# Self-attention of 16 heads over 512 tokens: softmax with a query's scores along a row, and transposed probabilities

**Profile.** How to read it: one execution, slowest core, us unless ns; L and a number is a source line. 1 busy time by engine, 2 the same in 40 slices (tenths; PEclk the granted TensorE clock), 3 DMA queues, 4 the chain that set the end, 5 groups by cost and what they waited for, 6 DMA issues and landing times. The chain is left out here.

```text
span 4885.5 us, 88755 instructions
## 1 busy us (share of the span) xinstructions
PE 4191.7 (86%) x25541; PEld 2673.7 (55%) x25541; DVE 3488.4 (71%) x17559; ACT 2252.5 (46%) x7305; POOL 396.2 (8%) x322
## 2 busy tenths in 40 slices
PE   8999999999999998758888888888862479699879
PEld 6888888888888886523333333333331245232556
DVE  7888888888888886647677777777644569444435
ACT  4555555555555554326455555555532112233213
POOL 0000000000000000111111111111100100133100
PEclk9999999999999998869888888888875579799979
DMA  0000000000000000121222222222200001000001
GB/s 28 2 2 2 2 2 2 2 2 2 2 2 2 2 2 10 45 64 26 47 51 47 51 47 51 47 51 47 48 16 8 0 23 32 24 10 7 18 5 34
DMA packets 81174, 105.27 MB, mean 22 GB/s; under 512 B 25967, under 2 KB 74282, under 8 KB 78763
## 3 DMA queue, kind: packets, MB, share of 16 engines
q1 hardware_dynamic: 80747, 100.28, 8.5%
HBM read 69.17 MB, written 30.26 MB: 20 GB/s over the span
## 5 line engine op out<-in xcount | busy, mean ns | idle before, releaser
L287 DVE CUSTOM_DVE_ANT_0 I-219junk<-I-215encw,I-218expo,I-227rec 128x77 f32<-128x77 f32 x3072 | 941.5, 356 | 5.5
L1315 DVE TENSOR_REDUCE I-41383nmax<-ps 128x1 f32<-128x512 f32 x768 | 501.4, 684 | 225.8 <-PE ps L984 218.9
L1203 ACT ACTIVATE I-41386prob<-ps 128x512 f32<-128x512 f32 x768 | 428.6, 596 | 234.7 <-PE ps L1021 232.0
L265 ACT ACTIVATE I-217tanh_s<-ps 128x77 f32<-128x77 f32 x1024 | 241.3, 236 | 595.0 <-PE ps L245 595.0
L245 PEld LDWEIGHTS ps<-I-212hist,I-49small 128*128 128x128 f32 x2048 | 304.9, 188 | 296.9 <-DVE I-212hist L323 296.8
L245 PE MATMUL ps<-I-212hist,I-49small 128*128 128x77 f32 x2048 | 456.5, 304 | 0.1
L251 PE MATMUL ps<-I-217tanh_s,I-49small 128*128 128x77 f32 x2048 | 454.6, 304 | 0.0
L984 PE MATMUL ps<-I-41377kS,I-41376qS 96*128 96x512 bf16 x768 | 333.4, 460 | 127.2 <-DVE I-41383nmax L1315 57.7
L247 PE MATMUL ps<-I-212hist,I-216uh_h 128*128 128x128 f32 x2048 | 439.9, 296 | 0.0
L252 PE MATMUL ps<-I-212hist,I-49small 128*128 128x128 f32 x2048 | 439.8, 296 | 0.0
L273 ACT ACTIVATE I-223hh<-I-229gate_t,I-228pre,I-222rh 128x1 f32<-128x1 f32 x1024 | 395.4, 386 | 84.6
(11 more groups left out here) (511 smaller groups left out, 7463.1 us busy)
## 6 DMA issues: line engine op xcount, KB each, us to landing
I-41376qS<-parts SPq DMA_DIRECT2D x24, 768.0 KB, 7.5
parts<-I-41395room SPq DMA_DIRECT2D x36, 384.0 KB, 2.5
parts<-I-41395room SPq DMA_DIRECT2D x36, 256.0 KB, 2.2
I-41377kS<-parts SPq DMA_DIRECT2D x12, 768.0 KB, 8.0
parts<-I-41395room SPq DMA_DIRECT2D x36, 128.0 KB, 1.8
I-49small<-in_layers SPq DMA_DIRECT2D x6, 768.0 KB, 8.9
I-41376qS<-I-41385mrow SPq DMA_DIRECT2D x192, 2.0 KB
I-41376qS<-I-41392crow SPq DMA_DIRECT2D x192, 2.0 KB
```

The source lines that it names most:

```text
L287: return e.tensor_tensor_reduce(junk[:, 2 * g + b, :], encw[:, g, b, :], expo[:, b, :], inv[:, b:b + 1], rec[:, b, g:g + 1], ALU.mult, ALU ...
L1203: e.activation(prob[:, tau % 2, j, :], k.ps[:, b, :], ACT.Exp, scale=scale).then_inc(free[b], 1)
L1315: e.tensor_reduce(nmax[:, U % HG, i, j:j + 1], k.ps[:, use[0], :], AX.X, ALU.max, negate=True).then_inc(free[use[0]], 1)
```

**Timings so far.**

| what | value |
|---|---|
| median of 3 runs | 4880.37 us |
| the profiled execution's own time | 4887.3 us |
| its span | 4885.5 us |
| TensorE busy over the span | 4191.7 us, 86% |
| VectorE, ScalarE, GpSimd busy over the span | 3488.4, 2252.5, 396.2 us |
| weights of this stage asked for, first and second (L2097) | at 4194.9 and 4195.3 us |
| start of the output projection behind the stage (L642) | at 4532.5 us |
| maximum of two heads' scores, 128x1024 (L2265) | 1226 ns each |
| exponential of 128x512 (L2251) | 595 ns each |

**Reference program.**

```python
def mha(xq, ctx, wq, wk, wv, wo, bo):
    ...
    scores = jnp.einsum('bhqd,bhkd->bhqk', q, k) / math.sqrt(DH)
    attn = jax.nn.softmax(scores, axis=-1)
    out = jnp.einsum('bhqk,bhkd->bhqd', attn, v)
    out = out.transpose(0, 2, 1, 3).reshape(b, sq, INNER)
    return out @ wo + bo
...
x = mha(h1, h1, attn1_wq, attn1_wk, attn1_wv, attn1_wo, attn1_bo) + x
```

**Patch.** The function is replaced by one with 64 units in a line (16 pairs, four blocks of 128 queries each). Scores are made once, a query on a partition. VectorE takes the maximum, ScalarE's exponential has it as bias and adds the row up as it goes, VectorE inverts the sum and GpSimd multiplies the probabilities with it. TensorE then transposes them, four 128x128 blocks for each head, two units later (LAG); ScalarE copies one head's transposes from PSUM and VectorE the other's. The weighing stands six units behind the scores (PV). The loops are unrolled, the output weights are loaded in the same stage, and there are three weight buffers in place of two.

```diff
-def attention3(nc, k, srcT, keysT, keys, w_qkv, wo, bo, x):
...
+def self_attention(nc, k, srcT, w_qkv, wo, bo, x):
     NP3 = NH3 // 2
+    pairs = [(n, b) for n in range(NP3) for b in range(B)]
+    NG = len(pairs)
+    NU = NG * TPB
+    LAG = 2
+    PV = LAG + TPB
     with ExitStack() as ctx:
+        w = [sbuf(ctx, nc, f"w{u}", [P, 3, P]) for u in range(3)]
         q = [sbuf(ctx, nc, f"q{u}", [P, T]) for u in range(2)]
         kk = [sbuf(ctx, nc, f"kk{u}", [P, T]) for u in range(2)]
+        V = [sbuf(ctx, nc, f"V{u}", [P, TPB, P]) for u in range(4)]
         wos = sbuf(ctx, nc, "wos", [P, NP3, D])
+        nmax = sbuf(ctx, nc, "nmax", [P, 2, 2])
+        total = sbuf(ctx, nc, "total", [P, 3, 2])
+        inv = sbuf(ctx, nc, "inv", [P, 3, 2])
+        prob = sbuf(ctx, nc, "prob", [P, 3, 2, T])
+        turned = sbuf(ctx, nc, "turned", [P, 2, 2, TPB, T])
         oT = sbuf(ctx, nc, "oT", [P, NP3, B * T])
+        scale = 1.0 / math.sqrt(DH3)
+        with stage(nc, "wo_in load0 load1 load2 made kept scored topped raised inverted divided flipped flat0 flat1 av out") as (block, s):
+            load = (s.load0, s.load1, s.load2)
+            score_ps = lambda u: k.ps[:, 2 + 2 * (u % 2):4 + 2 * (u % 2), :]
             @block.sync
             def _(e):
+                for n in range(NP3):
+                    if n >= 3:
+                        e.wait_ge(s.made, 3 * B * (n - 2))
+                    e.dma_start(w[n % 3][:], w_qkv[n]).then_inc(load[n % 3], 16)
+                    if n == 2:
+                        e.dma_start(wos[:], wo.rearrange("(c p) n -> p c n", p=P)).then_inc(s.wo_in, 16)
+                e.wait_ge(s.wo_in, 16)
+            @block.tensor
+            def _(e):
+                def project(G, part_):
+                    n, b = pairs[G]
+                    if part_ == 0:
+                        e.wait_ge(load[n % 3], 16 * (n // 3 + 1))
+                    if 3 * G + part_:
+                        e.wait_ge(s.kept, 3 * G + part_)
+                    if part_ < 2:
+                        mm = e.matmul(k.ps[:, 0, :], w[n % 3][:, part_, :], srcT[:, b * T:(b + 1) * T], start=True, stop=True)
+                    else:
+                        for i in range(TPB):
+                            mm = e.matmul(k.ps[:, 0, i * P:(i + 1) * P], srcT[:, b * T + i * P:b * T + (i + 1) * P],
+                                          w[n % 3][:, 2, :], start=(i == 0), stop=True, skip_group_check=True)
+                    mm.then_inc(s.made, 1)
+                def score(u):
+                    G, i = divmod(u, TPB)
+                    if i == 0:
+                        e.wait_ge(s.kept, 3 * G + 2)
+                    if u >= 2:
+                        e.wait_ge(s.raised, 2 * (u - 1))
+                    for a in range(2):
+                        head = slice(DH3 * a, DH3 * (a + 1))
+                        mm = e.matmul(score_ps(u)[:, a, :], q[G % 2][head, i * P:(i + 1) * P], kk[G % 2][head, :],
+                                      start=True, stop=True)
+                    mm.then_inc(s.scored, 1)
+                def flip(u):
+                    e.wait_ge(s.divided, u + 1)
+                    for a in range(2):
+                        if u:
+                            e.wait_ge((s.flat0, s.flat1)[a], u)
+                        for c in range(TPB):
+                            mm = e.transpose(k.ps[:, 6 + a, c * P:(c + 1) * P], prob[:, u % 3, a, c * P:(c + 1) * P], k.ident)
+                        mm.then_inc(s.flipped, 1)
+                def weigh(G, c):
+                    if c == 0:
+                        e.wait_ge(s.flat1, TPB * (G + 1))
+                        e.wait_ge(s.flat0, TPB * (G + 1))
+                        e.wait_ge(s.kept, 3 * G + 3)
+                        if G:
+                            e.wait_ge(s.out, G)
+                    for a in range(2):
+                        mm = e.matmul(k.ps[DH3 * a:DH3 * a + DH3, 1, :], V[G % 4][:, c, DH3 * a:DH3 * a + DH3],
+                                      turned[:, G % 2, a, c, :], start=(c == 0), stop=(c == TPB - 1), skip_group_check=True)
+                    if c == TPB - 1:
+                        mm.then_inc(s.av, 1)
+                for part_ in range(3):
+                    project(0, part_)
+                for t in range(NU + PV):
+                    G, i = divmod(t, TPB)
+                    if t < NU:
+                        score(t)
+                    if i < 3 and G + 1 < NG:
+                        project(G + 1, i)
+                    if 0 <= t - LAG < NU:
+                        flip(t - LAG)
+                    if t >= PV:
+                        weigh(*divmod(t - PV, TPB))
+            @block.scalar
+            def _(e):
+                def keep(G, part_):
+                    e.wait_ge(s.made, 3 * G + part_ + 1)
+                    if part_ < 2:
+                        if G >= 2:
+                            e.wait_ge(s.scored, TPB * (G - 1))
+                        e.activation((q, kk)[part_][G % 2][:], k.ps[:, 0, :], ACT.Copy).then_inc(s.kept, 1)
+                    else:
+                        if G >= 4:
+                            e.wait_ge(s.av, G - 3)
+                        e.activation(V[G % 4][:].rearrange("p c d -> p (c d)"), k.ps[:, 0, :], ACT.Copy).then_inc(s.kept, 1)
+                def raise_(u):
+                    e.wait_ge(s.topped, 2 * u + 2)
+                    if u >= 3:
+                        e.wait_ge(s.flipped, 2 * (u - 2))
+                    for a in range(2):
+                        e.activation(prob[:, u % 3, a, :], score_ps(u)[:, a, :], ACT.Exp, scale=scale,
+                                     bias=nmax[:, u % 2, a:a + 1], accum_out=total[:, u % 3, a:a + 1]).then_inc(s.raised, 1)
+                def flatten(u):
+                    G, i = divmod(u, TPB)
+                    e.wait_ge(s.flipped, 2 * u + 1)
+                    if G >= 2:
+                        e.wait_ge(s.av, G - 1)
+                    e.activation(turned[:, G % 2, 0, :, i * P:(i + 1) * P], k.ps[:, 6, :].rearrange("p (c q) -> p c q", q=P),
+                                 ACT.Copy).then_inc(s.flat0, 1)
+                for part_ in range(3):
+                    keep(0, part_)
+                for t in range(NU + LAG):
+                    G, i = divmod(t, TPB)
+                    if i < 3 and G + 1 < NG:
+                        keep(G + 1, i)
+                    if t < NU:
+                        raise_(t)
+                    if t >= LAG:
+                        flatten(t - LAG)
             @block.vector
             def _(e):
+                def top(u):
+                    e.wait_ge(s.scored, u + 1)
+                    if u >= 2:
+                        e.wait_ge(s.raised, 2 * (u - 1))
+                    e.tensor_reduce(nmax[:, u % 2, :], score_ps(u), AX.X, ALU.max, negate=True).then_inc(s.topped, 1)
+                    e.wait_ge(s.topped, 2 * u + 1)
+                    e.tensor_scalar(nmax[:, u % 2, :], nmax[:, u % 2, :], scale, None, ALU.mult).then_inc(s.topped, 1)
+                def invert(u):
+                    e.wait_ge(s.raised, 2 * u + 2)
+                    if u >= 3:
+                        e.wait_ge(s.divided, u - 2)
+                    e.reciprocal(inv[:, u % 3, :], total[:, u % 3, :]).then_inc(s.inverted, 1)
+                def flatten(u):
+                    G, i = divmod(u, TPB)
+                    e.wait_ge(s.flipped, 2 * u + 2)
+                    if G >= 2:
+                        e.wait_ge(s.av, G - 1)
+                    e.tensor_copy(turned[:, G % 2, 1, :, i * P:(i + 1) * P],
+                                  k.ps[:, 7, :].rearrange("p (c q) -> p c q", q=P)).then_inc(s.flat1, 1)
+                def keep_out(G):
+                    n, b = pairs[G]
+                    e.wait_ge(s.av, G + 1)
+                    e.tensor_copy(oT[:, n, b * T:(b + 1) * T], k.ps[:, 1, :]).then_inc(s.out, 1)
+                for t in range(NU + PV + 1):
+                    G, i = divmod(t - PV, TPB)
+                    if t < NU:
+                        top(t)
+                    if G >= 1 and i == 0:
+                        keep_out(G - 1)
+                    if 0 <= t - LAG < NU:
+                        flatten(t - LAG)
+                    if t < NU:
+                        invert(t)
+            @block.gpsimd
+            def _(e):
+                for u in range(NU):
+                    e.wait_ge(s.inverted, u + 1)
+                    e.tensor_tensor(prob[:, u % 3], prob[:, u % 3], inv[:, u % 3, :].unsqueeze(2).to_broadcast([P, 2, T]),
+                                    ALU.mult).then_inc(s.divided, 1)
         project_out(nc, k, [wos[:, c, :] for c in range(NP3)], [oT[:, c, :] for c in range(NP3)], x, bo)
...
-            own = [[(b * T + i * P, P) for i in range(TPB)] for b in range(B)]
             layer_norm(nc, k, z, nT, col(0, 0), col(0, 1))
-            attention3(nc, k, nT, nT, own, A["a1qkv"], A["a1wo"], R("bo1"), z)
```

(146 more changed lines are left out.)

**Effect.** Faster: a run takes 1.5% less time than it did.

The changed kernel takes 4806.27 us, the median of 4 runs (4805.01 to 4809.84); the kernel before took 4878.21 us, the median of 4 runs (4874.27 to 4881.4) on the same chip. The ratio is 0.9854, with a 95% interval of 0.9837 to 0.9871: 72 us less. The profiled execution has a span of 4803.2 us where the one before had 4885.5.

A forecast was written before the change was run, and what follows sets the result against it. TensorE was taken to bound the stage: about 7.5 us a pair removed, 4.2 added, net 3.3, over 16 pairs 53 us, with the ends cancelling; 4880 - 53 = 4827 us, range 4808 to 4862.

The forecast's parts named there:

- the second score product: TensorE's second product of the scores in the kernel before, removed by the change; forecast to save 4.2 us a pair.
- the turned maximum: Maximum transposed by TensorE in the kernel before for the second scores; turning 0.4 us, its products 1.6 us a pair.
- overlap: Neighbouring TensorE groups overlap by some 7% in summed rows, so 8.2 us removed a pair counts as about 7.5.
- 32 transposes: TensorE work added per pair, 128x128 each, at about 0.13 us; forecast to cost 4.2 us a pair.
- the wait for its split in front of it: TensorE's wait for the maximum's split before turning it; forecast to save 0.9 us a pair.
- the turning: TensorE's turning of the maximum in the kernel before; forecast to save 0.4 us a pair.
- the small loading stage: Separate stage in front of the attention, removed by the change; forecast to save perhaps 3 us.
- the drain of the last units: End of the changed stage; forecast to cost about as much as the front's loading stage saves, perhaps 3 us.
- The rival, that the in-order engines chain the units: In the changed stage each unit takes about 6.5 us, not 4; 4990 us in all; chance of slower 0.07.
- GpSimd's multiply: GpSimd multiplies four times a pair where it added three times; forecast 4 x 2.35 = 9.4 us, fitting below TensorE.
- the two-row products: TensorE's products with the turned maximum in the kernel before; forecast to save 1.6 us a pair.
- the sums over keys: TensorE's sums over keys in the kernel before, removed by the change; forecast to save 1.1 us a pair.

**Why the prediction was nearly right, and where it fell short.**

The prediction forecast 53 us less, from TensorE's rows, and put the time at 4827 us with a lower bound of 4808. The kernel took 4806, 72 us less, just outside the range.

**The main cause is the one forecast: TensorE bounds the stage before and after, and it is given less to do and less to wait for.** A pair of heads took 19.24 us before and takes 15.44 after, and TensorE is busy in 98.5% of that. With only the second score product put back into the changed kernel, 50 to 52.5 of the 72 us came back (4858.8 us), so TensorE has no room after the change. With TensorE's waits around the turned maximum taken out of the kernel before, the time fell by what they had cost (below), so it is the limit there too. In the whole stage TensorE's busy time fell by 40.7 us and its idle time by 28.8.

**The sizes of the work were about right.** The prediction let 7.3 us a pair of products go, took off 0.7 for overlap, and added 32 transposes at 0.13 us, 4.2; the net is 2.4 us. (It called the overlap 7%, which is 0.6 of its 8.2; the rows of that stretch add up to 252.8 us against 230.3 us busy, 9%, which gives the 0.7 that it used.) In the traces TensorE's busy time for a pair fell from 17.6 us (229.1 busy of 250 us, times 19.24) to 15.2 (147.7 of 150 us, times 15.44), by 2.4. A transpose took 0.131 us. A single term can be smaller than its rows: the second product, forecast at 4.2 us a pair, cost 3.4 when put back.

**The first step that failed is the idle time: "the wait for its split in front of it", 0.9 us a pair.** TensorE waited a second time behind the turning, 0.7 us a pair, because the next projection writes the bank that ScalarE was still copying the turned rows out of. With the split, the turning and the copy left out of the kernel before, and all large products kept, a pair fell by 2.04 us and the kernel by 35 us, to 4845.9; 0.9 and the turning's 0.4 would have made 21. The changed kernel keeps 0.2 us a pair of idle time, so 1.6 - 0.2 = 1.4 us went where 0.9 was counted: on 16 pairs 8 us of the shortfall.

**The second step that failed is the ends, which it let cancel.** The prediction set the small loading stage (3 us) against the drain of the last units (3 us). The stage gained 69.5 us, and 16 x 3.80 = 60.8 of it by the period, so the ends gave 8.7 us. By the traces the time from the first request to the first scores that go to the exponential fell from 34.1 to 11.3 us, 22.8 less; the drain costs 10.4 us more than before; and the 15 pairs between gave 3.8 us less than their period says. So the drain was put at less than a third of its size, and what the front gains besides the loading stage was put at nothing: merging the loading stage into the old kernel alone took 4.4 us, in one run. The rest was not tried by itself; the trace before shows TensorE busy only 5.4 of 10 us from 4210 to 4220 us, at a granted clock of 0.59, while the first pair's four maxima are taken one after another, with no other pair's work beside them. So 53 + 8 + 8.7 accounts for the stage's 69.5, but for rounding; the other 2.5 us of the 72 are within what runs differ by. That the total came as near as it did owes something to luck: the front and the drain, both several times the size forecast, largely offset each other.

**The rival, that the in-order engines chain the units, did not come.** The transposes stand two units behind the scores, and that distance hides a chain of 6.5 us from scores to multiplied probabilities. With one unit of distance it shows: TensorE waits for GpSimd's multiply, a unit takes 4.2 us and not 3.9, and the kernel 24 to 27 us more (4832.9 us). GpSimd's multiply was also priced too high, at 2.35 us; it took 1.89, off the path.

What stays open: the price of the transposes, of the two-row products and of the sums over keys was read from rows and not measured by taking each away. The pieces do fit: 3.4 for the second product, 2.0 for the turned maximum with both its waits, 1.6 and 1.1 for the two-row products and the sums, less 4.2 for the transposes and 0.2 of idle time that is left, make 3.7 us a pair, against 3.80 measured. Why the drain is as long as it is, and what the granted clock has to do with the front, no run shows.

**What to carry to other kernels.**

When an engine that is nearly always busy hands a result to a second engine and gets it back through a third, look for two waits, one in front of the returned work and one behind it, where a buffer comes free; ask which idle time remains in the whole stage and account for all of it. Price a removed product by the distance between starts in the timeline and not by its row's busy time, and read the ends of a stage as terms of their own.

**What the runs showed of the hardware that was not expected.**

A very short VectorE instruction took up to five times as long when GpSimd's multiply was running. Multiplying two maxima by a constant (L2190) took 0.17 us or up to 0.84. The timeline of the changed kernel (start, duration, engine):

```profile
4335.73 1.90 POOL L2226 TENSOR_TENSOR I-62545prob<-I-62545prob,I-62544inv 128x1024 f32<-128x1024 f32 x1 [2.35 <-DVE I-62544inv L2196]
...
4336.90 0.75 DVE L2190 TENSOR_SCALAR I-62542nmax<-I-62542nmax 128x2 f32<-128x2 f32 x1
...
4339.41 1.89 POOL L2226 TENSOR_TENSOR I-62545prob<-I-62545prob,I-62544inv 128x1024 f32<-128x1024 f32 x1 [1.78 <-DVE I-62544inv L2196]
...
4340.89 0.43 DVE L2190 TENSOR_SCALAR I-62542nmax<-I-62542nmax 128x2 f32<-128x2 f32 x1
...
4343.08 1.89 POOL L2226 TENSOR_TENSOR I-62545prob<-I-62545prob,I-62544inv 128x1024 f32<-128x1024 f32 x1 [1.78 <-DVE I-62544inv L2196]
...
4344.89 0.17 DVE L2190 TENSOR_SCALAR I-62542nmax<-I-62542nmax 128x2 f32<-128x2 f32 x1
```

Twice it ends within 0.02 us of GpSimd's multiply (4337.65 and 4337.63, 4341.32 and 4341.30); the third multiply ends at 4344.97, and the instruction that began 0.08 us ahead of that took the short time. The rest of the stage is alike: 35 of the 64 instructions began with 0.39 us or more of a multiply still to run, and each of these ended 0.02 to 0.04 us after that multiply; the other 29 took 0.17 us. (The reciprocals, L2196, all took 165 to 168 ns, but none ran beside a multiply, so they are no test.) The Trainium skill's page "SBUF — State Buffer", section "Who interferes with whom", counts tensor_scalar among the VectorE instructions that can enter a two-port mode, and says that one in such a mode waits until a GpSimd instruction that holds the shared pair of ports is done; the trace agrees, with the ends 0.02 to 0.04 us apart.

In the middle the hold costs nothing that shows, with TensorE busy 98.5% of the time. In the drain, where TensorE has no projections left, it stands in the chain from maximum to exponential to reciprocal, which VectorE goes through in order, and two units there take 3.63 and 3.67 us (TensorE's scores start at 4427.09, 4430.72 and 4434.39). That is close to the 3.86 us of a unit in the middle, so less work for TensorE alone should soon bring little; that is a reading of the trace and was not tried.
